# A state-space scan with its chunks as the outer loop, and the next stage's work placed inside the scan

## The diff under test

The scan takes all 16 states of a chunk before the next chunk, keeping 16 states in on-chip memory. While chunk c is scanned, all engines do chunk c-1's output product, norm, routing and row scatters at fixed steps (`late`). The last chunk's follow after the scan, mixed with the shared expert, then the plan. The inverse deviation is a power on GpSimd in place of a root on ScalarE and a reciprocal on VectorE; the skip term enters the sum as a product with a diagonal matrix on TensorE, and ScalarE copies the sum out; the two expert results are added to the residual one after the other on VectorE rather than paired on GpSimd first; three of the four chunks' delta sums move to GpSimd; z's gelu is taken before the scan; function tables are loaded by explicit instructions; the loops of the scan are written out. The first half's stages keep their order.

```diff
+        def scan_steps(step):
             for c in range(NCH):
-                step(STATES - 1, c)
+                for n in range(STATES):
+                    step(c, n, c * STATES + n)
...
+            def inverse_deviation(m, q):
+                pool.wait_ge(ln_mv, NCH * m + q + 1)
+                chunk = slice(q * TPC, (q + 1) * TPC)
+                pool.tensor_tensor(rstd[:, chunk], std[:, chunk], minus_half[:, :], ALU.pow).then_inc(ln_std, 1)
...
+                def late(c, n):
+                    if c == 0 and n in (1, 5, 9):
+                        add_ln((n + 3) // 4)
+                    if c == 0 and n in (3, 7, 11):
+                        times_u((n + 1) // 4)
+                    if c >= 1 and n == 4:
+                        inverse_deviation(2, c - 1)
+                    if c >= 1 and n in (11, 13, 15):
+                        send(1, c - 1, (n - 11) // 2)
+                    if c >= 2 and n in (1, 3, 5, 7, 9):
+                        send(1, c - 2, 3 + (n - 1) // 2)
+                def read_out(c, n, s):
+                    late(c, n)
                     pool.wait_ge(scanned, s + 1)
                     pool.wait_ge(c_copied, s + 1)
+                    if s >= 4:
+                        pool.wait_ge(summed, s - 3)
+                    pool.tensor_tensor(seen[:, s % 4, :], state[:, n, :], c_sb[:, s % 4, :], ALU.mult).then_inc(seen_ok, 1)
+                scan_steps(read_out)
+                for j in range(3, 7):
+                    send(1, 2, j)
+                inverse_deviation(2, 3)
+                send(1, 2, 7)
+                for j in range(TOPK * TPC):
+                    send(1, 3, j)
...
+                act.wait_ge(w_mamba, 16 * 8)
+                nc.scalar.activation(a_exp[:, :], a_log[:, :], ACT.Exp).then_inc(a_ok, 1)
                 copy_z(1)
+                act.preload_act_table_set("natural_log")
                 for c in range(NCH):
                     act.wait_ge(exp_ok, c + 1)
                     nc.scalar.activation(sp_ln[:, c, :], sp_exp[:, c, :], ACT.Ln, bias=1.0).then_inc(ln_ok, 1)
-                copy_z(2)
-                copy_z(3)
+                act.preload_act_table_set("gelu_and_others")
+                gelu_copied_z(1)
+                gelu_z(2)
+                gelu_z(3)
+                act.preload_act_table_set("exp_and_others")
...
+                def copy_y(c):
+                    act.wait_ge(summed, (c + 1) * STATES)
+                    nc.scalar.activation(y[:, c * CH:(c + 1) * CH], bank[SUM_BANK[c % 2]][:, :], ACT.Copy).then_inc(y_ok, 1)
+                def late(q, n):
+                    if n == 3:
+                        copy_y(q)
+                    if n == 6:
+                        apply(2, q)
+                    if n == 8:
+                        turn(2, q)
+                    if n == 9:
+                        second_rows(1, q)
+                    if n == 11:
+                        tangent(1, q)
...
-                dve.wait_ge(paired, NCH * ph + q + 1)
+                dve.wait_ge(back_in[q], 16 * (ph + 1))
                 if q == 0:
                     dve.wait_ge(ys_added, NCH * (ph + 1))
                 xq = xres[:, chunk(q), :]
+                nc.vector.tensor_tensor(xq, xq, back[:, 1, chunk(q), :], ALU.add).then_inc(paired, 1)
+                dve.wait_ge(paired, NCH * ph + q + 1)
                 nc.vector.tensor_tensor(xq, xq, back[:, 0, chunk(q), :], ALU.add).then_inc(back_added, 1)
                 dve.wait_ge(back_added, NCH * ph + q + 1)
             def add_mamba(q):
...
+                def drives(s):
+                    c = s // STATES
+                    if s % STATES == 0:
                         dve.wait_ge(du_pool if c else du_ok, max(c, 1))
+                    if s >= 4:
+                        dve.wait_ge(scanned, s - 3)
                     dve.wait_ge(b_ps, s + 1)
+                    nc.vector.tensor_tensor(drive[:, s % 4, :], du[:, c * CH:(c + 1) * CH], bank[B_BANK][:, :],
                                             ALU.mult).then_inc(driven, 1)
+                choose, place = routing(1)
+                def late(q, n):
+                    if n == 3:
+                        add_mamba(q)
+                        sums(2, q)
+                    if n == 4:
+                        scale(2, q)
+                    if n == 8:
+                        choose(q)
+                    if n == 10:
+                        place(q)
+                def scan(c, n, s):
+                    if s + 1 < STEPS:
+                        drives(s + 1)
                     dve.wait_ge(driven, s + 1)
                     dve.wait_ge(decay_ok, s + 1)
                     if c:
+                        dve.wait_ge(seen_ok, s - STATES + 1)
+                        dve.wait_ge(scanned, s - STATES + 1)
+                    elif 9 <= n < 12:
+                        dve.wait_ge(delta_pool, n - 8)
+                    nc.vector.tensor_tensor_scan(state[:, n, :], bank[DECAY_BANK[s % 2]][:, :], drive[:, s % 4, :],
+                                                 state[:, n, CH - 1:CH] if c else 0.0, ALU.mult, ALU.add).then_inc(scanned, 1)
+                    if c:
+                        late(c - 1, n)
+                dve.wait_ge(a_ok, 1)
+                nc.vector.tensor_scalar(a_neg[:, :], a_exp[:, :], -1.0, None, ALU.mult).then_inc(a_neg_ok, 1)
                 ln_sum(0)
                 times_u(0)
+                drives(0)
+                dve.wait_ge(exp_ok, NCH)
+                dve.wait_ge(ln_ok, NCH)
+                scan_steps(scan)
+                half_bias(1, 0)
+                half_bias(1, 1)
+                half_bias(1, 2)
+                add_mamba(3)
+                sums(2, 3)
+                scale(2, 3)
+                choose(3)
+                place(3)
+                make_plan(1)
+                half_bias(1, 3)
...
+                def skip(c):
+                    if c >= 2:
+                        pe.wait_ge(y_ok, c - 1)
+                    nc.tensor.matmul(bank[SUM_BANK[c % 2]][:, :], skip_diag[:, :], u[:, c * CH:(c + 1) * CH],
+                                     start=True, stop=False)
+                def add_state(s):
+                    c, n = s // STATES, s % STATES
+                    if n == 0:
+                        skip(c)
                     pe.wait_ge(seen_ok, s + 1)
+                    nc.tensor.matmul(bank[SUM_BANK[c % 2]][:, :], ident[:, :], seen[:, s % 4, :], start=False,
+                                     stop=(n == STATES - 1)).then_inc(summed, 1)
+                def output(q):
+                    pe.wait_ge(y_ok, q + 1)
+                    if q:
+                        pe.wait_ge(xT_ok, NCH * 2 + q)
+                    for t in range(q * TPC, (q + 1) * TPC):
+                        o = bank[LATE_BANK][:, (t % TPC) * P:(t % TPC + 1) * P]
                         nc.tensor.matmul(o, z[:, t, :], w_out[:, 1, :], start=True, stop=False)
                         ins = nc.tensor.matmul(o, y[:, t * P:(t + 1) * P], w_out[:, 0, :], start=False, stop=True)
                     ins.then_inc(o_ps, 1)
+                def late(q, n):
+                    if n == 3:
+                        output(q)
+                    if n == 7:
+                        turn(2, q)
+                    if n == 8:
+                        route(1, q)
+                    if n == 10:
+                        ranks(1, q)
...
+                def sums(c, n, s):
+                    if s + 1 < STEPS:
+                        broadcast(s + 1)
+                    if c:
+                        late(c - 1, n)
+                    if s >= 2:
+                        add_state(s - 2)
+                pe.wait_ge(rest_ok, NCH)
+                pe.wait_ge(low_ok, NCH)
+                pe.wait_ge(parts_ok, NCH)
+                pe.wait_ge(max_ok, NCH)
+                pe.wait_ge(abs_ok, NCH)
+                pe.wait_ge(z_conv, NCH)
+                pe.wait_ge(z_ok, 1)
+                pe.wait_ge(diag_ok, 1)
+                broadcast(0)
+                scan_steps(sums)
+                pe.wait_ge(driven, STEPS)
+                pe.wait_ge(c_copied, STEPS)
+                add_state(STEPS - 2)
+                shared_fc(1, 0, (0,))
+                add_state(STEPS - 1)
+                shared_fc(1, 0, (1,))
+                output(3)
+                shared_fc(1, 0, (2, 3))
+                shared_fc(1, 1, (0,))
+                turn(2, 3)
+                shared_fc(1, 1, (1,))
+                route(1, 3)
+                pe.wait_ge(scanned, STEPS)
+                shared_proj(1, 0, (0, 1))
+                shared_fc(1, 1, (2, 3))
+                ranks(1, 3)
+                shared_proj(1, 0, (2, 3))
+                shared_fc(1, 2)
+                shared_proj(1, 1)
+                shared_fc(1, 3)
+                shared_proj(1, 2)
+                shared_proj(1, 3)
```

(219 more changed lines are left out.)

348 lines of the change are left out of this document (96 added, 252 removed).

## The computation

```python
x = x + 0.5 * ffn(layernorm(x))
x = x + attn(layernorm(x))
x = x + 0.5 * ffn(layernorm(x))
# attn: 128 channels, 16 states
x, z = split(W_in product); x = gelu(conv(x)); z = gelu(conv(z))
delta = softplus(dt @ W_dt + b_dt)
h[t] = exp(delta[t] * A) * h[t-1] + delta[t] * u[t] * B[t]     # u is x after its gelu
y[t] = sum over states of h[t] * C[t]  +  u[t] * D
out  = concat(y, z) @ W_out
# ffn: one shared expert and the best 2 of 8 experts by the router's logits
out  = shared(x) + sum over the 2 of gate * expert(x)
```

## Where the time went without the edit

| What | us |
|---|---|
| time before, median | 478.34 |
| the profiled execution's own time | 479.26 |
| its span | 477.5 |
| busy: PE, VectorE, ScalarE, GpSimd | 380.8, 294.0, 253.4, 250.6 |
| first and last scan step | 200.8, 314.0 |
| first chunk's slots and gates ready for the second half | 333.6 |
| plan ready | 355.6 |
| first transposition of the second expert loop | 379.15 |

### Profiler output for the unedited kernel

The page is one execution under the profiler, slowest core; times in us unless marked ns, Lnnn a source line. Parts: engine busy times, 40 slices in busy tenths (PEclk is TensorE's granted clock), DMA queues, the critical chain, the costliest instruction groups (busy, mean ns, idle before and its releaser), DMA issues. The chain is left out here.

```text
span 477.5 us, 8965 instructions
## 1 busy us (share of the span) xinstructions
PE 380.8 (80%) x2247; PEld 269.6 (56%) x2248; DVE 294.0 (62%) x835; ACT 253.4 (53%) x597; POOL 250.6 (52%) x249
## 2 busy tenths in 40 slices
PE   2989659999990499598888888887999399999930
PEld 2746659999990233132222222266468299899930
DVE  6768114444441777989999999988581134344413
ACT  5453326655560668756676666757442065466510
POOL 3478715545543202667777777730777334455534
PEclk9989969999996599879999999997699799999985
DMA  7612724687734000000000000000114636767617
GB/s 231 202 52 74 241 56 118 186 222 200 197 117 157 22 0 0 0 1 1 0 0 0 0 0 0 0 1 2 50 58 130 199 87 189 198 180 203 190 35 234
DMA packets 38909, 45.76 MB, mean 96 GB/s; under 512 B 6194, under 2 KB 23368, under 8 KB 38880
## 3 DMA queue, kind: packets, MB, share of 16 engines
q1 hardware_dynamic: 34192, 36.94, 28.3%
q0 software_dynamic: 4544, 8.47, 5.0%
q10 hardware_dynamic: 144, 0.00, 0.0%
HBM read 34.82 MB, written 11.49 MB: 97 GB/s over the span
## 5 line engine op out<-in xcount | busy, mean ns | idle before, releaser
L604 ACT ACTIVATE place<-bank,place 128x128 f32<-128x128 f32 x312 | 89.2, 369 | 92.6 <-PE bank L1152 92.6
L456 POOL DMA_INDIRECT back<-slot_y,slot_x x78 | 76.7, 984 | 93.9 <-DVE slot_y L899 79.1
L495 POOL TENSOR_TENSOR place<-place 128x512 f32<-128x512 f32 x64 | 81.3, 1270 | 32.4 <-DVE place L1023 32.2
L445 POOL DMA_INDIRECT slots<-rows,slot x64 | 67.3, 1052 | 48.4 <-DVE rows L827 30.2
L1152 PE MATMUL bank<-place 128*128 128x128 f32 x624 | 85.7, 283 | 0.0
L1167 PE MATMUL bank<-wproj,place 128*128 x624 | 83.4, 277 | 1.8 <-issue 0.9
L1023 DVE TENSOR_TENSOR_SCAN place<-bank,place 128x512 f32<-128x512 f32 x64 | 80.6, 1260 | 0.1
L1152 PEld LDWEIGHTS bank<-place 128*128 128x128 f32 x624 | 78.9, 199 | 0.5 <-DVE place L887 0.4
L1167 PEld LDWEIGHTS bank<-wproj,place 128*128 128x128 f32 x624 | 75.8, 192 | 3.2 <-issue 3.0
L1273 PE MATMUL bank<-place,ident 128*128 128x512 f32 x128 | 67.8, 611 | 1.6 <-POOL place L495 1.6
L702 ACT ACTIVATE bank<-back_sb,a_neg 128x512 f32<-128x512 f32 x64 | 44.3, 692 | 35.9 <-DVE place L1023 35.9
(11 more groups left out here) (147 smaller groups left out, 456.6 us busy)
## 6 DMA issues: line engine op xcount, KB each, us to landing
place<-in_L_ffn_Wfc_b_dram SPq DMA_DIRECT2D x78, 258.0 KB, 3.3
slot_x<-slots SPq DMA_DIRECT2D x78, 65.0 KB, 2.9
back_sb<-back SPq DMA_DIRECT2D x8, 512.0 KB, 6.1
back<-slot_y,slot_x POOLq DMA_INDIRECT x78, 3.3
slots<-pad_rows SPq DMA_DIRECT2D x16, 65.0 KB, 2.0
xres<-_attn_hidden_states_dram SPq DMA_DIRECT2D x4, 256.0 KB, 3.9
slots<-rows,slot POOLq DMA_INDIRECT x64, 2.6
out_dram<-xres SPq DMA_DIRECT2D x4, 256.0 KB, 2.4
```

Source lines behind the costliest of these rows:

```text
L445: pool.indirect_dma_start(out=slots_dram[:, :], out_offset=bass.IndirectOffsetOnAxis(ap=slot[:, k, t:t + 1], axis=0), in_=rows[:, k, t, :] ...
L456: pool.indirect_dma_start(out=back_dram[:, :], out_offset=bass.IndirectOffsetOnAxis(ap=slot_x[:, r, ID:ID + 1].bitcast(I32), axis=0), in_= ...
L495: pool.tensor_tensor(seen[:, c, :], state[:, c, :], c_sb[:, c, :], ALU.mult).then_inc(seen_ok, 1)
L604: ins = nc.scalar.activation(slot_h[:, r % NEAR, h, :], bank[FC_BANK[r % NEAR]][:, h * P:(h + 1) * P], ACT.Gelu_apprx_tanh, bias=slot_w[:, ...
```

## A guess before measuring

VectorE was taken to pace the scan, with a fixed chain behind it; the expert loop would start at 381 instead of 379 us. The sum, 478.3 + 2 - 2.5, gave a forecast of 479 us, range 470 to 489 us.

## Timing with the edit

The kernel now needs 2.4% more time.

The changed kernel took 489.88 us (median of 4 runs, 488.92 to 493.55) against 479.0 us (4 runs, 477.74 to 480.69): ratio 1.0239, 95% interval 1.0175 to 1.0303. It is slower, and just above the predicted range.

A forecast was written before the change was run, and what follows sets the result against it.

The forecast's parts named there:

- VectorE sets the scan's pace, and the late work lands on this same engine: Scan: VectorE busy 112.5 of 114.0 us between 200 and 314 us; no step removed, three chunks' late work added there.
- The scan grows by 16.7 us of work and, by a guess, 3 us of waits, and ends at 334 us: Scan: VectorE's late work adds about 16.7 us, waits among five engines 3 us; end moves from 314 to about 334 us.
- The 5.6 us a chunk: Late work's price on VectorE: 22.3 us busy in the old kernel's window for all four chunks, 5.6 us each.
- The second expert loop starts 47 us after the scan: Behind the scan: last chunk 21 us, plan 6, queue 14.3, slot loads 6; loop starts at 381 us, previously 379 us.
- The scatters fit under VectorE's work on GpSimd: GpSimd in the scan: 16 products and 8 scatters make 31.1 us against VectorE's 33.7 us.
- About 1 us saved at the front by dropped table loads: Front of the kernel: dropping table loads saves about 1 us, one of the smaller terms.
- About 1.5 us saved at the end: End of the kernel: pairing on VectorE instead of GpSimd saves about 1.5 us.
- The way to a slower kernel that was named: Scan: small late in-order operations stall it, or scatters slow beside busy VectorE; 3 us more per late chunk, 488 us.

## Review

### Why the time went up by 11 us where no change was predicted

The main cause: the late work of three chunks (residual add, norm sums, routing, slot arithmetic) was put into a stage that VectorE paces, and a good part of it runs on VectorE. With that work moved behind the scan again, and everything else of the change kept, the scan fell from 142.7 to 114.9 us and the kernel from 489.9 to 482.5 us. Of the 27.8 us, 22.7 us were VectorE's busy time, which holds 5.3 us of waits for GpSimd, and 5.1 us its idle time. Products of no use, put on VectorE at the same steps of that kernel, lengthened the scan by 23.6 us for 22.4 us of work. What the late work inside the scan brought back behind it was 19.3 us: from the scan's end to the second expert loop's first load of slots it took 43.6 us in place of 62.9 us.

Point by point, each step of the prediction in a few words and what became of it:

- VectorE sets the scan's pace, and the late work lands on this same engine: right. It was busy 111.7 of 113.2 us in the old scan.
- The scan grows by 16.7 us of work and, by a guess, 3 us of waits, and ends at 334 us: this is the step that failed. The mechanism was right and a term was mis-sized: the scan grew by 29.5 us and ended at 343.4 us, with 23.2 us more of VectorE's busy time and 6.3 us more of its idle time. In the busy time are 5.3 us of waits that the profile counts as work. Without them VectorE's added work is 17.9 us, near the 16.7 us, so the term that failed is the guess of 3 us for waits: they were 5.3 + 6.3 = 11.6 us. The idle part is mostly VectorE waiting for TensorE's broadcast of B (6.5 us of its 7.8 us of idle time in the scan), the busy part is a wait for GpSimd. The 5.6 us a chunk had been read from a stage where GpSimd sent scatters and did no products, and there was no such wait in it. In the scan two small operations, each with both operands in SBUF, wait for GpSimd's product of two SBUF tensors: the margin between the two best logits takes 0.84 us in place of 0.17 us, and a pair of products for the slots 1.38 us in place of 0.29 us, together 1.76 us in each of three chunks. With one operand of each in PSUM they took 0.16 us and 0.28 us.
- The Trainium skill says this in "SBUF — State Buffer", section "Who interferes with whom": a VectorE instruction with two SBUF inputs contends with a GpSimd instruction that reads SBUF, and the later one waits for the whole instruction. The trace agrees: the 0.83 us margin ends when GpSimd's product ends, at 289.6 us. Taking these two waits away gained little, though: the next cast waited instead (0.67 us in place of 0.17 us), the scan was 2.2 us shorter, and the time was 490.7 us.
- The second expert loop starts 47 us after the scan, since routing, plan, padding and weights become the chain: right. It started 389.92 - 343.40 = 46.5 us after it. Term by term, the last chunk's path, the plan, the queue up to the last weights and the slots' loading took 20.1, 6.0, 15.6 and 4.9 us where 21, 6, 14.3 and 6 us were put. (The old first chunk's path, from which the 21 us were estimated, ended at 333.4 us and not at 333.6 us, which changes nothing.) With all scatters put behind the scan the kernel took 493.8 us, so hiding 19 of them was worth 3.9 us and not the 24 us of their length; the chain of the plan is almost as long.
- The scatters fit under VectorE's work on GpSimd: right. Those in the scan took 1.02 us in the mean, and without any of them in the scan it was not shorter (144.4 us). The last one does cost something: it stands ahead of GpSimd's last product, which ended 2.9 us after the scan, and 1.8 us after it with no scatters in the scan.
- About 1 us saved at the front by dropped table loads: no saving shows. The scan began at 200.7 us where it had begun at 200.8 us, and the first scatter left at 17.8 us where it had left at 16.8 us; the power on GpSimd takes 1.0 to 1.4 us where root and reciprocal took 0.30 and 0.15 us. About 1.5 us saved at the end: from the second loop's first transposition on the kernel was 0.9 us shorter.
- The way to a slower kernel that was named, 3 us more for each late chunk and 488 us, is near what came: the error of the scan's growth is 9.8 us, 3.3 us a chunk. Half of its reason held: small late operations and in-order waits do stall the scan. With work of the size of the late work on the other engines alone, the scan was 7.6 us longer than with none, by waits for TensorE's broadcast. The other half, slower scatters, did not hold.

What stays open: with all late work behind the scan the kernel is still 3.3 us above the old one, of which the scan explains 1.7 us. Its scan also began 2.4 us later in the one execution that was profiled, but with the same first half the changed kernel's scan did not.

### What to carry to other kernels

Work that is moved into a loop is hidden only if it stays off the engine that paces the loop, and not wholly even then: work on the other engines alone cost 7.6 us of scan here, by waits in their queues. Before a later stage is put into a loop, add its busy time engine by engine to the loop's. What falls on the pacing engine is paid in full (23.6 us for 22.4 us of work), and what can come back is bounded by the longest chain that stays behind the loop (here 43.6 us of 62.9 us stayed, though 19 of the 32 scatters were hidden). Take the price of small operations from a stage with the same neighbours, since an operation that waited for GpSimd's product showed here as busy, not as idle.

### What the runs showed of the hardware

- The wait of VectorE for GpSimd's product moved rather than ended when the operation that suffered it was changed: after margin and slot product were freed by an operand in PSUM, the cast of 128x8 behind them went from 171 to 674 ns, and it ended as GpSimd's product did, at 296.9 us. The section of "SBUF — State Buffer" in the Trainium skill cited above counts casts among the operations that can take the shared port pair, when their operands meet certain conditions; this row agrees.
- A power of 128x4 on GpSimd took 1.0 us, more than half of the 1.27 us of a 128x512 product there.
- With work of the size of the late work put into the scan on the other engines alone, an in-order queue cost VectorE 1.20 us a chunk where 16 matmul instructions of 128x128 (236.18 to 237.96 us) and a sum stood ahead of the broadcast of B at 238.82 us, and 1.06 us where the narrow products and a sum did (247.10 to 248.85 us), themselves behind a broadcast of C that had waited 0.71 us for ScalarE. TensorE was busy for only 106.7 of the scan's 122.5 us.
